# Alignment path and FP4 feed-forward: row sums moved to TensorE, finer weight pieces, and a reordered second tile

### What does this kernel compute?

```python
def align_one(small, large):                 # ctx (512x512), layernorm(x) (512x512)
    D = pairwise_euclidean(small, large)
    R = dtw_cost(D)      # R[i,j] = D[i,j] + min(R[i-1,j], R[i,j-1], R[i-1,j-1])
    i_idx, j_idx, valid = backtrack(R)       # from the last cell: argmin of diagonal, up, left
    return zeros.at[j_idx].add(small[i_idx] * valid)

def fp4_linear(x, w):    # blocks of 16: scale = max|block| / 6, values rounded to the FP4 grid
    return fp4_quant_dequant(x) @ fp4_quant_dequant(w).T

x = x + vmap(align_one)(ctx, layernorm(x))
z = layernorm(x)
gate, up = fp4_linear(z, w_gate), fp4_linear(z, w_up)          # 512 -> 1408
x = x + fp4_linear(silu(gate) * up, w_down)                    # 1408 -> 512
```

### What was edited?

In the path, the masked rows are kept for 32 rows at a time in two halves of a larger buffer, and 17 matmuls with the identity sum them into PSUM, from where one ScalarE copy writes the 32 sums; VectorE's `tensor_reduce` remains for the last four chunks of 8 rows alone. The place that it leaves is open to the weights. Three more units of weights, 32 in all, are in pieces of 64. Where the recurrence ends, the last edge shifts are left out, ScalarE applies the late masks while it copies the codes, VectorE applies the last one, and ScalarE's weight copies of the last chunk come after them. In the feed-forward, the second tile has an order of its own, and three ScalarE operations change places.

```diff
 # recurrence, VectorE: after the last compare
+        dve.wait_ge(codes_done, 2)
+        group = CB - 2
+        cells = codes.cells(S + LAG * group, LAG)
+        nc.vector.tensor_scalar(cells, cells, late["keep"][:, group:group + 1], late["up"][:, group:group + 1],
+                                ALU.mult, ALU.add).then_inc(codes_ready, 1)
...
 # recurrence, TensorE and ScalarE: edge shifts
-                if s < ROWS:
+                if s < ROWS - LAG:
...
 # recurrence, ScalarE
+        def copy_codes(chunk):
+            act.wait_ge(codes_summed, chunk + 1)
+            if not late_groups(chunk):
+                nc.scalar.activation(codes.cells(chunk * CH, CH), sums[:, :, :], ACT.Copy).then_inc(codes_copied, 1)
+            for group in late_groups(chunk):
+                at = S + LAG * group - chunk * CH
+                copied = nc.scalar.activation(codes.cells(chunk * CH + at, LAG), sums[:, at:at + LAG, :], ACT.Identity,
+                                              scale=late["keep"][:, group:group + 1],
+                                              bias=late["up"][:, group:group + 1])
...
-                fill.scalar(act, chunk, pair)
+                if chunk < CHUNKS_ - 1:
+                    fill.scalar(act, chunk, pair)
...
-                if pair == 3 and 1 < chunk:
-                    for group in late_groups(chunk - 2):
-                        after(group)
-        for chunk in (CHUNKS_ - 2, CHUNKS_ - 1):
-            for group in late_groups(chunk):
-                after(group)
+        for group in late_groups(CHUNKS_ - 2):
+            after(group)
+        for pair in range(CH // 2):
+            fill.scalar(act, CHUNKS_ - 1, pair)
...
 # path
-        self.X = sb("X", [PD, CH, 1 + CW])
+        self.X = sb("X", [PD, 2, BODY, 1 + CW])
...
+    sums = es.enter_context(nc.psum_tensor("b_sums", [PD, BODY], F32))
...
-            if q in COUNT_ROWS and chunk:
+            if q in count_rows(chunk):
                 counts(chunk - 1, COUNT_ROWS.index(q))
...
+        def sum_body(k, n):
+            rows = BODY if k else BODY - skipped
+            if n == 0:
+                pe.wait_ge(x_done, (k + 1) * NCH)
+                pe.wait_ge(body_kept, k)
+            for j in range((n * 17 + 3) // 4, ((n + 1) * 17 + 3) // 4):
+                last = nc.tensor.matmul(sums[:, 0:rows], c["ident"][0:PD, 0:PD], X[:, k % 2, 0:rows, j],
+                                        start=(j == 0), stop=(j == CW))
+            if n == 3:
+                last.then_inc(body_summed, 1)
...
                 fill.tensor(pe, CHUNKS_ + chunk, pair)
+                k, n = divmod(chunk * (CH // 2) + pair - 2, NCH * CH // 2)
+                if 0 < k < ITER and n < 4:
+                    sum_body(k - 1, n)
...
+                if 0 < k < ITER and n == 4:
+                    rows = BODY if k > 1 else BODY - skipped
+                    act.wait_ge(body_summed, k)
+                    nc.scalar.activation(red[:, SLOTS - BODY * k:SLOTS - BODY * k + rows], sums[:, 0:rows],
+                                         ACT.Copy).then_inc(body_kept, 1)
...
+def count_rows(chunk):
+    return COUNT_ROWS if chunk > CHUNKS_ - NCH else COUNT_ROWS[:1] if chunk else ()
...
 # free
-    first, taken = (SLOTS - ROWS, ()) if chunk == CHUNKS_ else (0, COUNT_ROWS)
-    return [2 * q for q in range(first, CH) if q not in taken]
+    first = SLOTS - ROWS if chunk == CHUNKS_ else 0
+    return [2 * q for q in range(first, CH) if q not in count_rows(chunk - CHUNKS_)]
...
-FINE = 29
+FINE = 32
...
 # feed_forward, VectorE's order in the second tile
+ORDERS[1] = "m h0 h1 h2 h3 h4 g0 h5 h6 g1 h7 E Z X0 X1 X2 X3 X4 g2 X5 X6 X7".split()
 ORDER = "h0 h1 h2 h3 h4 g0 m h5 h6 g1 h7 E Z X0 X1 X2 X3 X4 X5 X6 X7 y g2".split()
...
 # feed_forward, ScalarE; size_piece(i) is the wait for piece_steps[i] and the size() of before
             nc.scalar.activation(qx["parts"][:, 0, at], qx["a"][:, at], ACT.Copy
                                  ).then_inc(of_piece(i, first_hi, xhi)[0], 1)
+            if i == 1:
+                size_piece(2)
             piece_evac(i)
...
-            if inside(n, 2):
+            if inside(n, 2) and n > 1:
                 size_x(n + 2)
             if inside(n, 1):
                 xt_evac(n + 1, t + 1)
...
             silu(n, t, 2)
+            if n == 1:
+                size_x(3)
```

More of the change, by code:

```diff
@@ L529, in late_groups, with recurrence @@
     return [g for g in range(CB - 1) if (S + LAG * g + LAG - 1) // CH == chunk]
-def recurrence(nc, es, block, table, rings, edge, al, codes, gr, late, codes_ready, turns_kept, path_room, c, fill, stored):
+def recurrence(nc, es, block, table, rings, edge, al, codes, gr, late, codes_ready, codes_copied, turns_kept, path_room, c, fill, stored):
     def sem(name):
@@ L543, in recurrence @@
         sem(n) for n in ("min_done", "row_done", "shifted", "placed", "above_done", "codes_done", "turns_summed"))
-    codes_summed, codes_copied = sem("codes_summed"), sem("codes_copied")
+    codes_summed = sem("codes_summed")
     d_loaded = rings.loaded
@@ L667, in after @@
         def after(group):
[L669 to L673, removed]
+            act.wait_ge(codes_done, 1)
             cells = codes.cells(S + LAG * group, LAG)
@@ L676, in after @@
                                  bias=late["up"][:, group:group + 1]).then_inc(codes_ready, 1)
+        def copy_codes(chunk):
[7 more added lines that the diff above has]
+                                              bias=late["up"][:, group:group + 1])
+                if group == late_groups(chunk)[-1]:
+                    copied.then_inc(codes_copied, 1)
         def keep_turns(chunk):
@@ L696, in _ @@
                 if pair == 1 and 0 <= chunk - 2 < SUMMED:
-                    act.wait_ge(codes_summed, chunk - 1)
-                    nc.scalar.activation(codes.cells((chunk - 2) * CH, CH), sums[:, :, :],
-                                         ACT.Copy).then_inc(codes_copied, 1)
-                if pair == 3 and 1 < chunk:
-                    for group in late_groups(chunk - 2):
-                        after(group)
-        for chunk in (CHUNKS_ - 2, CHUNKS_ - 1):
-            for group in late_groups(chunk):
-                after(group)
+                    copy_codes(chunk - 2)
+        for group in late_groups(CHUNKS_ - 2):
+            after(group)
+        for pair in range(CH // 2):
+            fill.scalar(act, CHUNKS_ - 1, pair)
         keep_turns(CHUNKS_ - 2)
@@ L842, with path @@
 EARLY_CHUNK, SHARE_CHUNK = 70, 77
-def path(nc, es, block, edge, al, codes, gr, codes_ready, turns_kept, room, c, out_counts, fill, early, x, ctx_in):
+def path(nc, es, block, edge, al, codes, gr, codes_ready, codes_copied, turns_kept, room, c, out_counts, fill, early, x, ctx_in):
     def sem(name):
@@ L852, in path @@
     cnt = es.enter_context(nc.psum_tensor("b_cnt", [P, 2, NT, B], F32))
-    (row_done, shifted, placed, x_done, sum_done, cnt_ready, cnt_out) = (
-        sem(n) for n in ("row_done", "shifted", "placed", "x_done", "sum_done", "cnt_ready", "cnt_out"))
+    sums = es.enter_context(nc.psum_tensor("b_sums", [PD, BODY], F32))
+    (row_done, shifted, placed, x_done, sum_done, cnt_ready, cnt_out, body_summed, body_kept) = (
+        sem(n) for n in ("row_done", "shifted", "placed", "x_done", "sum_done", "cnt_ready", "cnt_out",
+                         "body_summed", "body_kept"))
     skipped = SLOTS - ROWS
@@ L872, in counts @@
             rows = CH if chunk else CH - skipped
+            x = X[:, chunk // NCH % 2, lo:lo + rows, :]
             if step == 0:
@@ L875, in counts @@
                     dve.wait_ge(turns_kept, CHUNKS_)
-                nc.vector.scalar_tensor_tensor(X[:, 0:rows, :], N[:, lo:lo + rows, 0:1 + 2 * CW:2], 0.0,
+                if chunk % NCH == 0 and chunk // NCH > 1:
+                    dve.wait_ge(body_summed, chunk // NCH - 1)
+                nc.vector.scalar_tensor_tensor(x, N[:, lo:lo + rows, 0:1 + 2 * CW:2], 0.0,
                                                gr[:, slot:slot + rows, :], ALU.is_gt, ALU.mult).then_inc(x_done, 1)
@@ L881, in counts @@
                 with nc.allow_low_precision(reason="whole numbers up to 2048"):
-                    nc.vector.tensor_reduce(red[:, slot:slot + rows], X[:, 0:rows, :], AX.X,
+                    nc.vector.tensor_reduce(red[:, slot:slot + rows], x, AX.X,
                                             ALU.add).then_inc(sum_done, 1)
@@ L886, in _ @@
         dve.sem_inc(placed, 1 + skipped // 2)
-        dve.wait_ge(codes_ready, CB - 1)
+        dve.wait_ge(codes_copied, SUMMED)
+        dve.wait_ge(codes_ready, len(late_groups(CHUNKS_ - 2)) + 1)
         for done in range(skipped, SLOTS):
@@ L935, in _ @@
                     if step == 0:
-                        pe.wait_ge(sum_done, (SLOTS - t * P) // CH)
+                        pe.wait_ge(body_kept, (SLOTS - t * P) // BODY)
                     if 0 <= step < CB // 2:
@@ L946, in _ @@
```

(19 more changed lines are left out.)

### What does the profiler show before the change?

One profiled execution on the slowest core, in us unless ns is written; L12 is line 12 of the kernel. 1 busy time (PEld: TensorE's weight loads), 2 busy tenths in 40 slices (PEclk: granted clock), 3 DMA queues, 4 the chain that ended last, 5 costly groups with the idle time before them and its releaser, 6 DMA issues. The chain is left out here.

```text
span 784.1 us, 13101 instructions; the slowest of 8 cores (781.9 to 784.1 us)
## 1 busy us (share of the span) xinstructions
PE 560.5 (71%) x3083; PEld 314.5 (40%) x3083; DVE 701.3 (89%) x4119; ACT 374.4 (48%) x1196; POOL 93.2 (12%) x112
## 2 busy tenths in 40 slices
PE   3964677777777777754445555565696599999998
PEld 2423444444444444432223333332343255555555
DVE  5788999999999999989999999999679789898493
ACT  3563555555555556765555554554133233433343
POOL 3330000000000000000000000000054444312111
PEclk9995555555555555555555555555699699999999
DMA  7122121212121112220000000000100000000000
GB/s 255 40 87 48 24 38 25 38 23 38 23 38 24 38 25 37 44 88 10 14 15 10 15 25 15 18 8 0 68 28 9 5 20 9 28 15 15 14 13 28
DMA packets 55610, 25.73 MB, mean 33 GB/s; under 512 B 44660, under 2 KB 45428, under 8 KB 55536
## 3 DMA queue, kind: packets, MB, share of 16 engines
q1 hardware_dynamic: 55536, 24.90, 12.6%
HBM read 19.66 MB, written 5.23 MB: 32 GB/s over the span
## 5 line engine op out<-in xcount | busy, mean ns | idle before, releaser
L653 PE MATMUL edge<-f_R,shift_back 64*64 64x2 f32 x636 | 117.8, 253 | 83.5 <-DVE f_R L602 82.2
L653 PEld LDWEIGHTS edge<-f_R,shift_back 64*64 64x64 f32 x636 | 90.5, 201 | 150.1 <-DVE f_R L602 150.1
L691 ACT ACTIVATE f_u<-edge,big_edge 64x2 f32<-64x2 f32 x318 | 82.9, 261 | 129.0 <-PE edge L653 127.2
L899 DVE TENSOR_TENSOR_SCAN b_N<-codes,b_N 64x33 f16<-64x33 f16 x636 | 136.2, 214 | 3.6 <-ACT codes L957 0.9
L930 PE MATMUL edge<-b_N,shift_on 64*64 64x2 f16 x316 | 66.4, 210 | 98.0 <-DVE b_N L899 93.9
L957 ACT ACTIVATE codes<-edge,last_edge 64x2 f16<-64x2 f32 x316 | 84.1, 266 | 98.7 <-PE edge L930 94.4
L1787 PE MATMUL m_gu<-wgu,m_xT 128*128 128x512 f16 (+1 forms) x576 | 122.7, 371 | 10.6 <-ACT m_xT L1504 10.1
L602 DVE TENSOR_TENSOR_SCAN f_R<-f_u,f_Dr 64x17 f32<-64x17 f32 x636 | 112.2, 176 | 1.5 <-issue 0.2
L594 DVE TENSOR_TENSOR f_u<-f_R 64x16 f32<-64x16 f32 x636 | 103.0, 162 | 1.4 <-PEq L167 0.8
L930 PEld LDWEIGHTS edge<-b_N,shift_on 64*64 64x64 f16 x316 | 39.3, 124 | 139.7 <-DVE b_N L899 139.2
L1787 PEld LDWEIGHTS m_gu<-wgu,m_xT 128*128 128x128 f16 x576 | 56.6, 100 | 69.7 <-ACT m_xT L1504 10.5
(11 more groups left out here) (189 smaller groups left out, 1038.1 us busy)
## 6 DMA issues: line engine op xcount, KB each, us to landing
p_raw<-in_L_ffn_w_gate_dram SPq DMA_DIRECT2D x11, 256.0 KB, 2.9
p_raw<-in_L_ffn_w_up_dram SPq DMA_DIRECT2D x11, 256.0 KB, 2.8
f_Dr<-table SPq DMA_DIRECT2D x160, 16.0 KB, 1.8
d_xin<-in_x_dram SPq DMA_DIRECT2D x4, 512.0 KB, 7.8
table<-d_s SPq DMA_DIRECT2D x8, 256.0 KB, 2.0
p_raw<-in_L_ffn_w_down_dram SPq DMA_DIRECT2D x8, 256.0 KB, 2.6
m_craw<-in_ctx_dram SPq DMA_DIRECT2D x2, 1024.0 KB, 6.2
m_xin<-in_x_dram SPq DMA_DIRECT2D x8, 256.0 KB, 2.8
```

The lines of the kernel that those rows point to most:

```text
L653: nc.tensor.matmul(edge[:, (s // 2) % 2, 0:2], c["shift_back"][:, :], R[:, r - 1:r + 1, CW], start=True, stop=True).then_inc(shifted, 1)
L691: nc.scalar.activation(u[:, at:at + 2, 0], edge[:, (s // 2) % 2, 0:2], ACT.Identity, bias=c["big_edge"][0:PD, 0:1]).then_inc(placed, 1)
L899: nc.vector.tensor_tensor_scan(N[:, rho, 0:1 + 2 * CW], codes.halves(SLOTS - 1 - done), N[:, (rho + 1) % BODY, 0:1 + 2 * CW], 1.0, ALU.is_ ...
```

### How fast was the old version?

| | |
|---|---|
| time, median of 3 runs | 786.47 us (786.34 to 786.54) |
| profiled execution: time, span of its slowest core | 785.85 us, 784.1 us |
| spans of the 8 cores | 781.9 to 784.1 us |
| busy share: PE, DVE, ACT, POOL | 71%, 89%, 48%, 12% |
| granted TensorE clock, recurrence and path (60 to 540 us) | 0.50 |
| granted TensorE clock, feed-forward (660 to 784 us) | 1.00 |

### What did the forecast say?

The loop of scan, edge shift and edge copy was taken to set the path's pace. Sum: 786.5 - 1.5 - 2 - 2 + 1 - 3.5 = 778.5 us, 8 times in 10 between 773 and 782.5 us.

### Faster or slower?

New time over old: 0.9901, so faster.

The kernel takes 777.59 us (median of 6 runs) where the kernel before takes 786.4 us in the same rounds: a ratio of 0.9901, 95% interval 0.9886 to 0.9916, so 7.8 us less by the ratio. The profiled execution has a span of 775.5 us on its slowest core (772.5 to 775.5 over the cores); before it was 784.1.

The account below looks back on a forecast made before the run.

Parts of the forecast that it names:

- the other two places: The start of the path, where 1.5 us was taken off, and the feed-forward, where 3.5 us was.
- The end of the recurrence: Where the path begins, VectorE waited 2.48 us for ScalarE's late masks; spreading these takes 1.5 us off.
- The row sum brings little: In the path with 64-wide pieces, the removed sum stood in the edge loop's slack, so little gain; no figure.
- Three more units of weights in halves: In the path, some ten groups of eight rows go from 2.69 to about 2.5 us: 2 us off.
- The freed place ends the weights sooner: Weights end about two chunks sooner, relieving the path's last ten chunks, with two VectorE operations between scans: 2 us off.
- The small matmuls: TensorE's 17 small matmuls per 32 rows, and the copy, may delay an edge now and then: 1 us added.
- The feed-forward: Third tile's x copy goes some 8 us sooner, but VectorE's order holds TensorE back: 3.5 us off, kept to the end.
- The feared case: Small matmuls and copy delay edge shifts 0.3 us in four of every 16 pairs: some 20 us, ending about 798.

### Why was the prediction right?

The kernel became 7.8 us faster by the ratio, 777.6 us against a predicted 778.5. The main cause is the feed-forward: with its part of the change alone on the kernel before, that stage went from 231.5 to 226.3 us, and in the kernel after it takes 227.1. Where the gain comes from was foreseen; that the total came so close is in part luck. Several terms were off, one of them with the wrong sign, and the errors cancelled: the path gave 1.4 us where 3 were forecast, and the other two places together gave 6.5 where 5 were.

- *The end of the recurrence, 1.5 us off.* Right, a little more: VectorE's wait for the late masks went from 2.48 us to nothing, and the gap between the last scan of the recurrence and the first of the path from 3.43 to 1.40 us.
- *The row sum brings little where pieces are 64 wide, since the loop of scan, edge shift and edge copy sets the pace.* Right, and shown: with 76 row sums left out and their places empty, eight rows still took 2.49 us, and 19.8 us of busy time bought 0.9 us of the path.
- *Three more units of weights in halves, that is in pieces 64 wide, 2 us off.* This step failed, with the wrong sign. With 29 units in halves and all else as after, the path took 206.9 us, against 207.6 with 32. Eight rows with wide pieces do take 2.69 us, as predicted; what the step left out is that finer pieces need more places, so the weights end later (192.5 us into the path, against 170.5), among groups that have a second operation between scans already. There eight rows took up to 3.5 us with 32 fine units and up to 2.9 with 29.
- *The freed place ends the weights sooner, 2 us off.* Right in kind and too small. With the small matmuls left out, the path took 204.9 us with the place free, against 209.0 with the sums on VectorE, although the halves cost 0.7 in between: 4.1 us net, some 4.8 without the halves. Of these 0.9 are the row sums' own absence, so that the place is worth some 3.9 (estimates, as these were not run together).
- *The small matmuls, 1 us on.* Too small: leaving them and their copy out took 2.6 us off the path. They cost most where they meet the count matmuls and the weights' transposes in TensorE's queue; there two groups of eight rows took 3.5 us, and 2.7 without them. The feared case, 0.3 us for every pair of rows with such matmuls and some 20 us in all (23 for 76 such pairs), did not come: most of these pairs have room between two edge shifts.
- *The feed-forward, 3.5 us off, less than the 8 us by which TensorE's copy comes sooner, as VectorE's order then holds it back.* Right in kind, and 4.5 us in size. TensorE began the third tile 9.2 us sooner and then waited for VectorE: 1.60 us for a gate, and 1.97 us before the alignment product, whose mask VectorE makes after the third tile's gate. That TensorE would be busy without a break from there on did not hold. What reached the end was what VectorE no longer lost. With the copy alone let through sooner, by one ScalarE step moved behind it in the kernel before, the stage took 228.9 us in place of 231.5, which is 2.6 us; the other 1.9 lie for the most part in VectorE's turn for the second tile, which has the new order and takes 24.7 us in place of 26.5, a term that the prediction did not have. Nor did it have the reason for the 2.6. In the kernel before, after 10.12 us without work, TensorE ran the first 5.8 us of the third tile at a granted clock of 0.50, its first 24 matmuls took 8.20 us in place of 5.35, and VectorE waited 2.59 us for them. On the core where that clock rose 3.1 us earlier in the tile VectorE waited 1.04.

### What carries over to other kernels?

An operation that stands in the slack of a loop of several engines is worth what its place is worth to others, not its busy time: leave it out in an experiment, with the place empty, before moving it. Work given to an engine that passes messages in such a loop should go where its queue is short, as its price is paid where it meets other work there. When the start of a stage moves by 9 us, look at the engine that has to keep up: the end moves by what that engine stops losing. And when TensorE has sat idle, read the granted clock of the stretch behind the wait: here 24 matmuls that began late also took 8.20 us in place of 5.35.

### What did the runs show of the hardware that was not expected?

VectorE and GpSimd hold each other up. GpSimd builds the mask in three steps, the boxes (`m_pa`, `m_pb`, `m_pa`). In the kernel before they fall among VectorE's large h steps (timeline, core 1):

```profile
598.06 1.04 POOL L1429 TENSOR_TENSOR m_pa<-columns,m_first 128x512 f32<-128x512 f32 x1 [3.74 <-DVE m_path L1607]
598.29 2.28 DVE L1016 SCALAR_TENSOR_TENSOR m_qh_a<-m_qh_m,m_qh_a 128x1408 f32<-128x1408 bf16 x1 [0.32 <-ACT m_qh_m L1027]
599.06 2.42 POOL L1430 TENSOR_TENSOR m_pb<-m_last,columns 128x512 f32<-128x512 f32 x1
600.61 2.35 DVE L1018 SCALAR_TENSOR_TENSOR m_qh_a<-m_qh_m,m_qh_a 128x1408 f32<-128x1408 bf16 x1
601.56 2.53 POOL L1432 TENSOR_TENSOR m_pa<-m_pa,m_pb 128x512 f32<-128x512 f32 x1
```

In the kernel after most of them come earlier (timeline, core 1):

```profile
589.48 1.04 POOL L1479 TENSOR_TENSOR m_pb<-m_last,columns 128x512 f32<-128x512 f32 x1
590.42 1.63 DVE L1055 TENSOR_TENSOR m_qh_a<-m_h,m_qh_inv 128x1408 f32<-128x1408 f32 x1
590.60 2.58 POOL L1481 TENSOR_TENSOR m_pa<-m_pa,m_pb 128x512 f32<-128x512 f32 x1
```

Before, three 128x1408 steps took 2.28, 2.35 and 2.09 us; in the kernel after, with the boxes at 588.5 to 593.2 us, the same three take 1.63, 1.62 and 1.61, while small steps that now lie beside GpSimd's work grew (the scales from 0.40 to 1.18 us). This is 1.9 us less on the large steps and 0.7 more on the small ones, both in the trace; that it makes most of the 1.8 us by which the second tile's turn became shorter is argued from that, as no run changed the boxes alone. The Trainium skill, in "Trainium Architecture — The Big Picture", section "What this means for kernel authors", says that on the engine side of SBUF, the on-chip memory of the engines, only VectorE and GpSimd contend, over a port pair that they share, and that one locks the other out. The trace agrees: the step that began second ended about its own length after the first one's end. The box of 598.06 ended at 599.10 and VectorE's step beside it at 600.57, 1.47 us later (1.62 is its length with no box beside it); the box of 599.06 then ended at 601.48, 0.91 us later (1.04 beside small steps). Where the large step began first, at 590.42 in the kernel after, it took its 1.63 us, and the box beside it 2.58.
